# Attention product in fp32, positions added in VectorE's eviction, norm arithmetic on GpSimd

## The edit

The query features and the sums (`kv`) stay in fp32, and the attention product is one fp32 matmul for each pair of heads and block of positions, where three fp16 ones stood; the operations that made their halves on ScalarE, VectorE and GpSimd are gone, and the query features get two buffers. The position table stays in fp32 and is added by VectorE when it evicts the embedding from PSUM, which ScalarE did; the four identity matmuls go away. The addition of epsilon (norms 1 and 2) and the scaled negative mean of norm 1 move from VectorE to GpSimd; norms 2, 3 and 4 subtract the mean and multiply, with no scaled mean. The order of the work on TensorE, VectorE, ScalarE and GpSimd and the order of the banks are changed, and two parts of the hand-over to the hidden layer swap places.

```diff
-        JOBS = (("embed", 0, "h0", 1, 1), ("x1T", 1, "x1T_lo", 1, 1), ("attn0", 3, "an", 2, 1),
-                ("k", 1, "k_hi", 1, 1), ("q", 1, "q_hi", 1, 1), ("attn1", 3, "an", 2, 2),
-                ("v", 1, "v_f", 1, 1), ("aT", 3, "aT_lo", 1, 1), ("kv", 2, "kv_lo", 1, 1),
+        JOBS = (("x1T", 1, "x1T_lo", 1, 1), ("attn1", 3, "an", 2, 2), ("embed", 0, "h0", 1, 1),
+                ("attn0", 3, "an", 2, 1), ("q", 1, "q_hi", 1, 1), ("aT", 3, "aT_lo", 1, 1),
+                ("v", 1, "v_f", 1, 1), ("kv", 2, "kv_hi", 2, 2), ("k", 1, "k_hi", 1, 1),
                 ("out", 3, "y", 1, 1))
...
-        qf = [carve("work", [PAIRS, S], F16) for _ in range(2)]
-        kv_hl = [carve("work", [PAIRS, 2 * HV], F16) for _ in range(2)]
+        qfeat = [feat[2:4], [carve("work", [4, S], F32) for _ in range(2)]]
+        kv_s = carve("work", [PAIRS, 2 * HV], F32)
...
# TensorE
-                        for hl in range(2):
-                            mm = pe.matmul(dst[:, k * D:(k + 1) * D], identh[:, :], pos_hl[:, hl, k, :],
-                                           start=False, stop=(hl == 1))
...
-                            mm = split_mm(dst[:, g * 2 * HV:(g + 1) * 2 * HV],
-                                          [qf[hl][:, slot(g), k * P:(k + 1) * P] for hl in range(2)],
-                                          [kv_hl[hl][:, g, :] for hl in range(2)], True, True)
+                            mm = pe.matmul(dst[:, g * 2 * HV:(g + 1) * 2 * HV],
+                                           qfeat[w][slot(g) // 4][:, slot(g) % 4, k * P:(k + 1) * P], kv_s[:, g, :],
+                                           start=True, stop=True)
...
# ScalarE
-                def query_high(k):
...
-                    A(qf[0][:, 4 * k:4 * k + 4, :], feat[2 + k], ACT.Copy).then_inc(sem("qf_hi"), 1)
...
-                    A(h_all[:, ds(t * (NT * D), NT * D)], bank_of(u, "embed")[:, :], ACT.Copy, scale=1.0 / TABLE_UP
-                      ).then_inc(sem("h0"), 1)
...
# VectorE
-                        ins = STT(out=kv_hl[1][r, :, d], in0=kvb[r, :, 0:HV], scalar=KV_DOWN, in1=kv_hl[0][r, :, d],
-                                  op0=ALU.mult, op1=ALU.subtract)
...
+                    STT(out=h_all[:, ds(t * (NT * D), NT * D)], in0=bank_of(u, "embed")[:, :], scalar=1.0 / TABLE_UP,
+                        in1=pos_tab[:, :, :].rearrange("p k d -> p (k d)"), op0=ALU.mult, op1=ALU.add).then_inc(sem("h0"), 1)
...
-                    TS(veps[:, 0, :], mv[:, 0, :, 1], EPS_LN, None, ALU.add).then_inc(sem("veps1"), 1)
...
-                    after(dve, "rstd1", s + 1)
-                    after(dve, "x1", NT * s)
-                    STT(out=nmr[:, 0, :], in0=mv[:, 0, :, 0], scalar=-1.0, in1=rstd[:, 0, :], op0=ALU.mult, op1=ALU.mult
-                        ).then_inc(sem("nmr1"), 1)
...
-                    TT(qf[1][:, 0:2, :], feat[2][:, 0:2, :], qf[0][:, 0:2, :], ALU.subtract).then_inc(sem("qf_lo0"), 1)
...
-                        TS(y2[:, k, :], y2[:, k, :], rstd[:, 0, k:k + 1], nmr[:, 0, k:k + 1], ALU.mult, ALU.add
+                        TS(y2[:, k, :], y2[:, k, :], mv[:, 0, k, 0:1], rstd[:, 0, k:k + 1], ALU.subtract, ALU.mult
...
# GpSimd
+            def deviation(n, s):
+                i = n - 1
+                after(pool, f"ag{n}", s + 1)
+                pool.tensor_tensor(veps[:, i, :], mv[:, i, :, 1], eps_ln[:, :], ALU.add).then_inc(sem(f"veps{n}"), 1)
+                power(n, s)
+                if n == 1:
+                    pool.wait_ge(sem("setup_done"), 1)
+                    after(pool, "rstd1", s + 1)
+                    for k in range(NT):
+                        ins = pool.tensor_scalar(nmr[:, 0, k:k + 1], mv[:, 0, k, 0:1], rstd[:, 0, k:k + 1], -1.0, ALU.mult,
+                                                 ALU.mult)
+                    ins.then_inc(sem("nmr1"), 1)
...
-                    pool.tensor_tensor(qf[1][:, 4:8, :], feat[3], qf[0][:, 4:8, :], ALU.subtract
-                                       ).then_inc(sem("qf_lo1"), 1)
```

More of the change, by code:

```diff
@@ L98, in both_layers @@
                                    (hidden, 1, "turn"), (attention, B + 2, "first"), (hidden, 1, "up"),
-                                   (attention, B + 2, "product"), (hidden, 2, "up"), (attention, B + 2, "back"),
-                                   (hidden, 2, "down"), (hidden, 2, "turn"), (attention, B + 2, "out"),
+                                   (attention, B + 2, "product"), (hidden, 2, "up"), (hidden, 2, "turn"),
+                                   (attention, B + 2, "back"), (hidden, 2, "down"), (attention, B + 2, "out"),
                                    (attention, B + 3, ALL)):
@@ L140, in language_tower @@
         small = sb("small", [P, 64], F32)
-        identh = sb("identh", [P, P], F16)
-        pos_hl = sb("pos_hl", [P, 2, NT, D], F16)
+        pos_tab = sb("pos_tab", [P, NT, D], F32)
         tab_hl = sb("tab_hl", [P, 2, 2, D], F16)
@@ L166, in language_tower @@
         mhalf = sb("mhalf", [P, NT], F32)
+        eps_ln = sb("eps_ln", [P, NT], F32)
         psum = [ctx.enter_context(nc.psum_tensor(f"bank{i}", [P, 1024 if i < 4 else 512], F32)) for i in
@@ L201, in language_tower @@
         turns = carve("x", [NT, NS * HALF], F32)
-        pos_tab = carve("x", [NT, D], F32)
         prec_raw = sb("prec_raw", [8, D], F32)
@@ L294, in language_tower @@
         SIN_STEPS = 2 * 6
-        CONST_PARTS = 7
+        CONST_PARTS = 6
         ROWS = P // PD
@@ L469, in attention_pe @@
                     pe.wait_ge(sem("proj_in"), 16 * 2 * ROWS)
+                s = t
+                if live(s, B):
+                    dst = job_bank(t, u, "embed")
+                    after(pe, "onehot", 2 * s + 2)
+                    for k in range(NT):
+                        for n, (c, hl) in enumerate(((0, 0), (0, 1), (1, 0), (1, 1))):
+                            mm = pe.matmul(dst[:, k * D:(k + 1) * D], onehot[:, c, k * P:(k + 1) * P],
+                                           tab_hl[:, hl, c, :], start=(n == 0), stop=(n == 3))
+                    mm.then_inc(sem("embed_mm"), 1)
                 s = t - 3
@@ L506, in attention_pe @@
                 if live(s, B):
-                    after(pe, "x1T_lo", s + 1)
-                    head_rows(1, "k", t, u)
+                    head_rows(0, "q", t, u)
                 s = t - 3
                 if live(s, B) and part in (ALL, "product"):
[L511 to L514, removed]
+                    after(pe, "kv_hi", 2 * s + 2)
+                    after(pe, "qfeat", 2 * s + 2)
                     for k in range(NT):
                         dst = job_bank(t, u, f"attn{k}")
-                        if isinstance(t, int) and t == B + 1 and k == 1:
-                            after(pe, "x2T_lo", 1)
                         for g in range(PAIRS):
-                            mm = split_mm(dst[:, g * 2 * HV:(g + 1) * 2 * HV],
-                                          [qf[hl][:, slot(g), k * P:(k + 1) * P] for hl in range(2)],
-                                          [kv_hl[hl][:, g, :] for hl in range(2)], True, True)
+                            mm = pe.matmul(dst[:, g * 2 * HV:(g + 1) * 2 * HV],
+                                           qfeat[w][slot(g) // 4][:, slot(g) % 4, k * P:(k + 1) * P], kv_s[:, g, :],
+                                           start=True, stop=True)
                         mm.then_inc(sem("attn_mm"), 1)
+                s = t - 1
+                if live(s, B):
+                    dst = job_bank(t, u, "v")
+                    for k in range(NT):
+                        for c in range(DC):
+                            mm = split_mm(dst[:, k * D:(k + 1) * D],
+                                          [x1T[hl][:, c, k * P:(k + 1) * P] for hl in range(2)],
+                                          [wqkv_hl[:, hl, c, 2 * D:3 * D] for hl in range(2)], c == 0, c == DC - 1)
+                    mm.then_inc(sem("v_mm"), 1)
                 s = t - 2
@@ L547, in attention_pe @@
                 if live(s, B):
[L548 to L554, removed]
+                    after(pe, "x1T_lo", s + 1)
+                    head_rows(1, "k", t, u)
                 s = t - 2
@@ L584, in hidden_pe @@
                 for when, step, name, count in (
-                        ("turn", 0, "aT_lo", B - 2), ("turn", 1, "an", 2 * B - 2), ("up", 1, "qfeat", 2 * B),
-                        ("up", 1, "weights_lo", 4), ("turn", 2, "aT_lo", B), ("down", 2, "an", 2 * B),
-                        ("down", 3, "y", B)):
+                        ("turn", 0, "k_hi", B), ("turn", 1, "v_f", B), ("up", 1, "qfeat", 2 * B),
+                        ("up", 1, "weights_lo", 4), ("down", 2, "an", 2 * B), ("down", 3, "y", B)):
                     if isinstance(t, int) and t == step and part in (ALL, when):
@@ L830, in attention_act @@
                       ACT.Copy, scale=1.0 / WEIGHT_UP).then_inc(sem("v_f"), 1)
+                s = t - 3
+                if live(s, B) and part in (ALL, "back"):
```

(138 more changed lines are left out.)

66 lines of the change are left out of this document (8 added, 58 removed).

## The program it belongs to

```python
h = tok(x)                                   # 16 rows of 256 tokens, 256 features
h = h + attention(layernorm(h))              # 16 heads of 16, 64 features a head
h = h + quantized_ffn(layernorm(h))

# tok: out = positions(s) + table rows picked by the token, its level and its precedence
# attention, x the normalized h:
q, k, v = split(x @ w_qkv.T)                 # to heads
q_f = elu(q @ proj) + 1;  k_f = elu(k @ proj) + 1
kv = sum over n of k_f * v;  k_sum = sum over n of k_f
attn = (q_f @ kv) / (q_f @ k_sum + eps)
x = layernorm(x + attn @ w_out.T + b_out) * gamma + beta
x = layernorm(x + gelu(x @ w1.T + b1) @ w2.T + b2) * gamma + beta
```

## The kernel as it stood

| | before |
|---|---|
| median of 3 runs | 594.12 us (592.59 to 594.16) |
| profiled execution, its time / its span | 593.93 us / 592.1 us |
| TensorE (PE) busy | 475.5 us, 80% |
| VectorE (DVE) busy | 501.1 us, 85% |
| ScalarE (ACT) busy | 379.1 us, 64% |
| GpSimd (POOL) busy | 280.5 us, 47% |
| granted TensorE clock, mean | 0.953 |

### Its profile

The page is one execution under the profiler, slowest core; times in us unless marked ns, Lnnn a source line. Parts: engine busy times, 40 slices in busy tenths (PEclk is TensorE's granted clock), DMA queues, the critical chain, the costliest instruction groups (busy, mean ns, idle before and its releaser), DMA issues.

```text
span 592.1 us, 15533 instructions
## 1 busy us (share of the span) xinstructions
PE 475.5 (80%) x5927; PEld 377.5 (64%) x5932; DVE 501.1 (85%) x1083; ACT 379.1 (64%) x573; POOL 280.5 (47%) x247
## 2 busy tenths in 40 slices
PE   0056998888888888878998999999999247785786
PEld 0045787777777777767887988888988123332343
DVE  8747799999999999886668999999998839999697
ACT  1617887777777777775644657654643447774992
POOL 2001356666666666677375665676665412220000
PEclk9978999999999999997999999999999669999599
DMA  5250100000000100000032000000100000000134
GB/s 138 66 177 19 20 20 21 23 20 22 20 20 19 48 7 2 3 11 25 4 113 99 19 19 24 32 19 20 37 1 2 0 0 2 0 0 0 37 106 142
DMA packets 17456, 20.08 MB, mean 34 GB/s; under 512 B 2389, under 2 KB 14466, under 8 KB 17410
## 3 DMA queue, kind: packets, MB, share of 16 engines
q1 hardware_dynamic: 17410, 19.46, 10.3%
HBM read 11.05 MB, written 4.21 MB: 26 GB/s over the span
## 4 chain that ended last, share of the span: by engine, by line
PE 27%; issue 25%; DVE 24%; POOL 10%; ACT 9%; SPq 2%; DMA 2%; DVEq 1%; POOLq 0%; ACTq 0%
PE bank L414 17%; POOL rstd L1452 4%; POOL work L1473 2%; DVE work L1121 2%; ACT work L748 2%; SPq L323 2%; PE bank L486 2%; DVE x_all L1311 2%; PE bank L696 2%; DVE stats L1175 2%; DVE work L1223 1%; POOL hid_w L1531 1%; DMA work<-x_all 1%; PE bank L465 1%; DVE stats L1273 1%
## 5 line engine op out<-in xcount | busy, mean ns | idle before, releaser
L1452 POOL TENSOR_TENSOR rstd<-veps,mhalf 128x2 f32<-128x2 f32 x64 | 53.2, 840 | 95.2 <-DVE veps L1209 55.3
L858 ACT ACTIVATE work<-bank,b_c 128x256 f32<-128x256 f32 x128 | 52.5, 469 | 65.6 <-PE bank L414 65.6
L1121 DVE SCALAR_TENSOR_TENSOR work<-work,bank 128x1024 f32<-128x1024 f32 x64 | 76.5, 1216 | 16.4 <-ACT work L756 14.4
L414 PE MATMUL bank<-work,hid_w 128*128 128x256 f16 x768 | 86.5, 273 | 2.9 <-DVE work L1320 2.0
L414 PE MATMUL bank<-hid_w,work 128*128 128x256 f16 x768 | 86.3, 273 | 0.0
L414 PEld LDWEIGHTS bank<-work,hid_w 128*128 128x128 f16 x768 | 74.7, 98 | 12.8 <-DVE work L1320 3.2
L414 PEld LDWEIGHTS bank<-hid_w,work 128*128 128x128 f16 x768 | 75.1, 98 | 8.6
L756 ACT ACTIVATE work<-bank,cols 128x1024 f32<-128x1024 f32 x32 | 33.9, 1111 | 32.0 <-PE bank L531 32.0
L414 PE MATMUL bank<-work,wqkv_hl 128*128 128x256 f16 x384 | 49.6, 282 | 4.7 <-DVE work L1142 4.7
L414 PEld LDWEIGHTS bank<-work,wqkv_hl 128*128 128x128 f16 x384 | 37.4, 101 | 15.3 <-DVE work L1142 5.1
L1493 POOL TENSOR_TENSOR work<-work 128x1024 f16<-128x1024 f32 x16 | 34.1, 2130 | 26.7 <-ACT work L762 26.7
(11 more groups left out here) (214 smaller groups left out, 1146.6 us busy)
## 6 DMA issues: line engine op xcount, KB each, us to landing
work<-x_all SPq DMA_DIRECT2D x16, 256.0 KB, 2.4
out_h<-x_all SPq DMA_DIRECT2D x7, 512.0 KB, 2.9
tokb<-in_x SPq DMA_DIRECT2D x16, 128.0 KB
tokb<-in_x SPq DMA_DIRECT2D x16, 122.0 KB
x_all<-in_w1T SPq DMA_DIRECT2D x1, 1024.0 KB, 4.9
x_all<-in_w2T SPq DMA_DIRECT2D x1, 1024.0 KB, 7.4
h_all<-in_wqkvT SPq DMA_DIRECT2D x1, 768.0 KB, 7.6
work<-in_w_down SPq DMA_DIRECT2D x1, 704.0 KB, 7.1
```

Of the source, the lines that this page charges most:

```text
L414: mm = pe.matmul(dst, lhs[a], rhs[b], start=first and n == 0, stop=last and n == 2)
L858: A(hid[k][:, g, :], bank2[k][:, g * S:(g + 1) * S], ACT.Gelu, scale=1.0 / WEIGHT_UP, bias=b1_c[:, c:c + 1]).then_inc(sem("gelu"), 1)
L1121: STT(out=f, in0=f, scalar=1.0, in1=bank2[k][:, :], op0=ALU.min, op1=ALU.max).then_inc(sem(name), 1)
L1452: pool.tensor_tensor(rstd[:, (n - 1) % 2, :], veps[:, (n - 1) % 2, :], mhalf[:, :], ALU.pow).then_inc(sem(f"rstd{n}"), 1)
```

## Timing with the edit

Run time went up by 3.6%.

The changed kernel took 616.26 us (median of 4 runs, 613.69 to 617.07), the one before 594.14 us beside it: a ratio of 1.036, 95% interval 1.031 to 1.0409. It is slower by 22 us where 19 us less had been forecast.

The account below looks back on a forecast made before the run. The prediction took TensorE to bound the attention loop once VectorE was relieved: 1.1 us less in 16 turns, 18 us, plus perhaps 1 us of setup, giving 575.0 us, 8 times in 10 between 560 and 588.

Parts of the forecast that it names:

- VectorE loses over 2 us a turn and leaves TensorE as the bound.: Attention loop: VectorE, whose order closes the 14.23 us turn, sheds over 2 us net of an added eviction; TensorE then bounds.
- The price: Attention product on TensorE: 16 fp32 products at 0.11 us each, at most about 1.8 us a turn, replacing 1.36 us.
- The rest of the sum: TensorE's attention work besides the product: about 12.8 us a turn in all, with at most about 1.8 for the product.
- The four position matmuls: TensorE's attention turn: four matmuls go away, saving about 0.43 us by the rate of the output product's twelve, 1.47 us.
- the sentence on how it could end slower: Attention loop: an fp32 product of 34 columns costing 0.25 us makes TensorE's turn about 15 us, time 607; slower 0.07.
- TensorE's work near 12.8 us makes a turn near 13.1.: Attention loop: TensorE's work stays near 12.8 us; with some handover loss, a turn is 1.1 us shorter, 18 us over 16.
- The hidden layer gains little.: Hidden layer: little gain, because it is full of matmuls on TensorE; no size given.
- The setup gains perhaps 1 us.: Setup, apart from the attention loop's turns: a gain of perhaps 1 us.

## Afterwards

### Why the prediction was wrong

The main cause of the loss is the fp32 attention product. It occupies TensorE for 3.50 us of a turn where the three-part fp16 product took 1.36, on an engine that the change made the bound (60.00 of 60 us busy), and at its end the granted clock falls to 1.2 GHz in about every other turn, 1.6 us each time. With the product written as three wide matmuls for each block instead of eight narrow ones, five of eight operands left out and nothing else altered, the time is 592.69 us instead of 616.26: the product's excess and the falls that follow it are worth 23.6 us, the whole loss of 22. That no gain was left then has a second cause, a loop through the single y buffer: VectorE's eviction of the output projection into y waits for GpSimd's norm of the tile before. With a second buffer beside the wide product the time is 574.07 us, 18.6 less. With the fp16 halves put back in the new order and one y buffer it was still 611.58 us, held by that loop.

Point by point:

- *"VectorE loses over 2 us a turn and leaves TensorE as the bound."* Right for the changed kernel: VectorE's busy time fell from 12.9 to 10.8 us a turn, and TensorE's records leave no gap. But TensorE is the bound there because its own work grew; with the cheaper product the loop through y was.
The price was taken from fp32 transposes, which are one instruction each. The trace of before had the proper neighbour: the query-feature product, fp32 too, is written as 8 matmuls a tile and recorded as 16. Both stand among the groups of 150 to 250 us, seven turns (the transposes, written as 4, are L465):

  ```profile
  L531 PE MATMUL bank<-work,pw 32*128 32x256 f32 x112 | 7.2, 374 | 0.0
  ...
  L465 PE MATMUL bank<-ident,work 128*128 128x128 f32 x28 | 4.2, 273 | 0.0
  ```

  The Trainium skill's FP8 and Floating Point Precision (TensorE Precision Notes) speaks of four passes through the array for true fp32. This trace shows two records for each matmul, and how many passes one holds is not visible here. The rest of the sum held: 14.51 less 3.50 leaves 11.0 us for TensorE's other work, as 12.8 less 1.8 did. (The four position matmuls come to 0.49 us by the rate that is named, not 0.43, which changes nothing.) TensorE's turn became 14.51 us instead of 12.8, very near the 15 us of the sentence on how it could end slower (0.25 us a product; it was 0.22); that sentence's 607 us lacks the falls and the loss in the hidden layer.
- *Granted clock: no term in the forecast.* The kernel before kept the full 2.4 GHz from 90 to 210 us, the changed one fell to 1.2 GHz in six of twelve turns. With the two blocks of the product parted by the v projection, and a second y buffer so that this delays nothing, the clock stayed at full rate and the time was 609.10 us: the falls cost 7.2 us by this comparison, and 9.6 by the six longer turns. The Trainium skill's TensorE: Matmul & The Clock Gate (HAM oscillation) ties falls to gaps in which the engine is idle. Here the records show no gap and the clock fell all the same, at the end of 3.5 us of instructions of 34 columns whose weight loads fill the same time.
- *"TensorE's work near 12.8 us makes a turn near 13.1."* This failed for a second reason. With the product's cost taken away the turn was 14.05 us, not 13.1, and the time no better than before. VectorE's eviction into the single y buffer waited for GpSimd's norm 2 of the tile before. The new order put that norm's aggregate, and so epsilon and the power, behind the division, and GpSimd's subtract-and-multiply took 1.22 us a piece where multiply-and-add had taken 0.56. With a second y buffer on top of the cheaper product the turn was 12.4 us and the time 574.07 us. The forecast read the relief of one engine as the length of the turn and did not follow the new order round to its next wait. That its 575 us is so near 574.07 is luck: this kernel leaves out five of eight operands, its turn is shorter than the 13.1 us that were forecast, and its hidden layer takes 188.67 us instead of 179.63.
- *"The hidden layer gains little."* It lost 5.5 us. Without the scaled means VectorE's final normalization starts together with GpSimd's gamma multiply and is held by it: 1293 ns a piece instead of 859. With norms 3 and 4 put back the hidden layer took 180.70 us instead of 185.15 (179.63 before), and the kernel 610.73 us. The Trainium skill's SBUF — State Buffer (SBUF: two separate sides) says that VectorE and GpSimd share a port pair which, for some VectorE operations, is an exclusive lock for a whole instruction. The trace agrees, with VectorE's pair (404.18 to 406.95 us) ending within 0.2 us of GpSimd's two operations (404.19 to 406.80).
- *"The setup gains perhaps 1 us."* Not seen: the first output product starts at 76.41 us instead of 75.93.

The kernel with the product in fp16 halves again but the new order took 611.58 us, a turn of 15.08 us with TensorE idle for 17% of the stretch from 150 to 210 us: the loop through y held it, 1.0 us longer than with the wide product. So going back to halves alone doesn't rescue the change as long as y has one buffer; whether halves and two y buffers together would was not tried. Of the 15.4 us that the attention loop lost in the profiled executions, 9.6 are the falls, 2.8 the longer turn at full clock, and 3.0 lie in the last three turns on the way into the hidden layer, where the cause stays open.

### What to carry to other kernels

Before three fp16 matmuls are swapped for one in fp32, count the recorded instructions of an fp32 matmul in the trace and price it by its weight load when it has few columns: here the swap turned 48 instructions of 0.028 us into 32 of 0.109. When an engine is relieved, follow the new order on all engines once round to the next wait on a single buffer before the gain is booked; a second buffer was worth 18.6 us here, once TensorE allowed it. A removed small operation can also have been what kept two engines from meeting: look at what starts beside its successor.

### What the runs showed of the hardware that was not expected

- The granted clock fell to 1.2 GHz on a TensorE that was busy without a gap, after 3.5 us of fp32 matmuls of 34 columns, in six of twelve steady turns, and came back about 3.4 us later. Parting the same matmuls into two stretches of 1.8 us kept it at 2.4 GHz, with TensorE busy 59.15 us of 60.
- An fp32 matmul of 34 columns was recorded as two instructions of 0.109 us each; with two to three times the columns (102 and 68) an instruction took 0.107.
- GpSimd's normalization of 128x256 elements in fp32 with two per-partition operands took 1.22 us as subtract and multiply (mean, reciprocal deviation) and 0.56 us as multiply and add (reciprocal deviation, scaled mean). Whether the operations or the operands make the difference was not tried.
- A VectorE operation could last as long as the GpSimd operation beside it: in the kernel before, the two-element multiply took 1.15 us while GpSimd added beta, and 0.16 with GpSimd idle (at 37.26 us).

```profile
188.29 1.28 POOL L1484 TENSOR_TENSOR x_all<-work,beta_r 128x512 f32 x1
188.44 1.15 DVE L1218 SCALAR_TENSOR_TENSOR nmr<-mv,rstd 128x2 f32<-128x2 f32 x1 [0.42 <-POOL rstd L1452]
```
